# Gate transposes on VectorE, tile 0 in two pieces, and tile turns as identity matmuls among the V matmuls

### What is the reference?

```python
def ref(x, ...):                       # x: 4 x 2048 x 4096
    xn = layernorm(x)
    # attention: 32 query heads, 8 key/value heads, head size 128
    q, k, v = rope(xn @ wq + bq), rope(xn @ wk + bk), xn @ wv + bv
    s = softmax(q @ k.T / sqrt(128)) @ v
    # gate: dense layer plus 8 rank-16 experts, weighted by a sparsemax router
    weights = sparsemax(xn @ W_router.T + b_router)
    h = einsum('bsd,edr->bser', xn, lora_A)
    f = xn @ W_base.T + b_base + einsum('bser,bse,ero->bso', h, weights, lora_B)
    return x + s * silu(f)
```

### What was edited?

Gate: the DMA transpose on the SyncE queue goes. After `gate_y`, VectorE turns the block itself: one transpose, which turns 32x32 blocks in place, and 16 copies of 32 partitions by 128 elements that put the blocks where they belong, with drains between.

First stage: the load of tile 0 is cut into two halves of columns with a semaphore each; the identity and the norm constant come in f32 over the SyncE queue and are cast by VectorE; VectorE normalises each tile in two halves. Tiles 0 to 4 are turned as before, with the V pieces of tiles 0 to 3 in another order. Tiles 5 to 15 are turned by plain matmuls on the identity into f32 PSUM, in eight parts of four, which stand between the V matmuls of the tile ahead, from its ninth on; ScalarE copies eight parts of 128x512 f32 in place of four of 128x1024 bf16. The load of tile t+3 still waits for the end of the turn of tile t.

```diff
+def turned(t):
+    return 4 * (t + 1) if t < 5 else 20 + 8 * (t - 4)
...
-            x_load(0)
-            e.dma_start(out=c_id[:], in_=i128).then_inc(s_id, 16)
-            e.dma_start(out=c_m32[:], in_=m32).then_inc(s_m32, 16)
+            x_load(0)                # two halves of 2048 columns, s_xp[0][q]
...
             for t in range(3, NT):
-                e.wait_ge(s_tr, 4 * (t - 2))
+                e.wait_ge(s_tr, turned(t - 3))
                 x_load(t)
...
-                    e.dma_start_transpose(out=ych[g % 4].rearrange("p (t c) -> p t c", c=128), in_=yfeat).then_inc(s_yt, 16)
...
-                e.tensor_scalar(x, x, rsd, nmr, ALU.mult, ALU.add).then_inc(s_xn, 1)
+                e.tensor_scalar(x[:, :2048], x[:, :2048], rsd, nmr, ALU.mult, ALU.add).then_inc(s_xn, 1)
+                e.tensor_scalar(x[:, 2048:], x[:, 2048:], rsd, nmr, ALU.mult, ALU.add).then_inc(s_xn, 1)
...
             def gate_y(g):
                 e.wait_ge(s_t, g + 1)
-                if g >= 1:
-                    e.wait_ge(s_yt, 16 * g)
                 e.scalar_tensor_tensor(out=yfeat, in0=tbuf, scalar=1.0, in1=ubuf,
                                        op0=ALU.add, op1=ALU.mult).then_inc(s_y, 1)
+                e.drain()
+                e.transpose(yblk, yfeat)
+                e.drain()
+                y5 = yblk.rearrange("p (k r j) -> p k r j", k=4, r=4)
+                y4 = ych[g % 4].rearrange("p (k c) -> p k c", c=128)
+                for q in range(4):
+                    for r in range(4):
+                        e.tensor_copy(y4[32 * r:32 * r + 32, :, 32 * q:32 * q + 32], y5[32 * q:32 * q + 32, :, r, :])
+                e.drain()
...
                 e.activation(sdv, mv[:, 1:2], AF.Sqrt, bias=c_eps[:], scale=1.0).then_inc(s_sd, 1)
                 tb, c0 = t // 4, 128 * (t % 4)
-                for i in range(4):
+                for i in range(8 if t >= 5 else 0):
+                    e.wait_ge(s_tr, turned(t - 1) + i + 1)
+                    e.copy(xn4[:, tb, 4 * i:4 * i + 4, c0:c0 + 128],
+                           bank[i % 4][:].rearrange("p (fc c) -> p fc c", c=128)).then_inc(s_tev, 1)
+                for i in range(4 if t < 5 else 0):
...
+            def turn_part(t, i):
+                e.wait_ge(s_xn, 2 * t + i // 4 + 1)
+                e.wait_ge(s_tev, turned(t - 1) + i - 3)
+                for j in range(4):
+                    fc = 4 * i + j
+                    mm = e.matmul(bank[i % 4][:, 128 * j:128 * j + 128], xs[t % 3][:, 128 * fc:128 * fc + 128], c_id[:],
+                                  start=True, stop=True)
+                mm.then_inc(s_tr, 1)
+
             def value(t, k, n):
-                e.wait_ge(s_tev, 4 * t + 4)
...
                 for fc in range(32):
+                    if t < 5 and fc % 8 == 0:
+                        e.wait_ge(s_tev, 4 * t + fc // 8 + 1)
+                    if t >= 5 and fc % 4 == 0:
+                        e.wait_ge(s_tev, turned(t - 1) + fc // 4 + 1)
                     mm = e.matmul(bank[4 + t % 4][:, 128 * k:128 * (k + n)], tile_of(t)[:, fc, :],
                                   wv4[:, k:k + n, fc, :], start=fc == 0, stop=fc == 31)
+                    if n == 4 and t + 1 < NT and fc >= 8 and fc % 3 == 2:
+                        turn_part(t + 1, (fc - 8) // 3)
...
             for t in range(4, NT):
-                if t + 1 < NT:
-                    turn(t + 1)
                 value(t, 0, 4)
```

More of the change, by code:

```diff
@@ L18 @@
 NT = 16
+NPT = 1
 RSC = 0.08838834764831843
@@ L172, in build_nc @@
         ych = [b16(36352 + 1024 * i, 512) for i in range(4)]
-        turned, wide, wideT = b16(44544, 512), f32(45568, 32), f32(45696, 32)
+        turnd, wide, wideT = b16(44544, 512), f32(45568, 32), f32(45696, 32)
         ubuf, tbuf, prod = f32(40448, 512), f32(42496, 512), f32(44544, 512)
@@ L176, in build_nc @@
         yfeat = b16(50688, 512)
+        yblk = turnd
         hwT = b16(51712, 2048)
@@ L186, in build_nc @@
         sdv, rsd, nmr = f32(60616, 1), f32(60620, 1), f32(60624, 1)
+        id32, m32f = f32(61440, 128), f32(61952, 128)
         htok = b16(59904, 2048)
@@ L196, in build_nc @@
         s_x = [sem("s_x0"), sem("s_x1"), sem("s_x2")]
+        s_xp = [[sem(f"s_xp{t}_{q}") for q in range(2)] for t in range(NPT)]
         s_wv = [sem(f"s_wv{i}") for i in range(4)]
@@ L200, in build_nc @@
         s_out = [sem("s_out0"), sem("s_out1")]
-        s_yt = sem("s_yt")
         s_tr, s_v, s_lg, s_fill, s_s, s_av = sem("s_tr"), sem("s_v"), sem("s_lg"), sem("s_fill"), sem("s_s"), sem("s_av")
@@ L209, in build_nc @@
         s_sd, s_tev, s_exp, s_sq, s_t, s_hwT = sem("s_sd"), sem("s_tev"), sem("s_exp"), sem("s_sq"), sem("s_t"), sem("s_hwT")
-        s_ini, s_var, s_xn, s_vadd, s_lev, s_hw = sem("s_ini"), sem("s_var"), sem("s_xn"), sem("s_vadd"), sem("s_lev"), sem("s_hw")
+        s_ini, s_idc, s_mc, s_var, s_xn, s_vadd, s_lev, s_hw = sem("s_ini"), sem("s_idc"), sem("s_mc"), sem("s_var"), sem("s_xn"), sem("s_vadd"), sem("s_lev"), sem("s_hw")
         s_rope, s_nmax, s_bq, s_y, s_avf, s_res = sem("s_rope"), sem("s_nmax"), sem("s_bq"), sem("s_y"), sem("s_avf"), sem("s_res")
@@ L220, in x_load @@
             def x_load(t):
-                e.dma_start(out=xs[t % 3], in_=xb[128 * t:128 * t + 128, :]).then_inc(s_x[t % 3], 16)
+                if t < NPT:
+                    for q in range(2):
+                        e.dma_start(out=xs[t % 3][:, 2048 * q:2048 * q + 2048],
+                                    in_=xb[128 * t:128 * t + 128, 2048 * q:2048 * q + 2048]).then_inc(s_xp[t][q], 16)
+                else:
+                    e.dma_start(out=xs[t % 3], in_=xb[128 * t:128 * t + 128, :]).then_inc(s_x[t % 3], 16)
             def wv_load(k):
@@ L238, in _ @@
                     wv_load(t - 1)
-            e.wait_ge(s_tr, 4 * NT)
+            e.wait_ge(s_tr, turned(NT - 1))
             e.dma_start(out=law3.rearrange("p fc c -> p (fc c)"), in_=law).then_inc(s_law, 16)
@@ L264, in _ @@
         def _(e):
+            e.dma_start(out=id32, in_=i128).then_inc(s_id, 16)
+            e.wait_ge(s_tr, 12)
+            e.dma_start(out=m32f, in_=m32).then_inc(s_m32, 16)
             e.dma_start(out=c_bq[:], in_=bq2).then_inc(s_cst, 16)
@@ L275, in _ @@
                 n = st - PRO
-                for g in GATE_Y.get(st, ()):
-                    e.wait_ge(s_y, g + 1)
-                    if g >= 1:
-                        e.wait_ge(s_yt, 16 * g)
-                    if g >= 4:
-                        e.wait_ge(s_avf, g - 3)
-                    e.dma_start_transpose(out=ych[g % 4].rearrange("p (t c) -> p t c", c=128), in_=yfeat).then_inc(s_yt, 16)
                 if n % 16 == 1 and 1 < n <= 64 * NH + 1:
@@ L305, in vadd @@
                                 bvrow.rearrange("p (k c) -> p k c", c=128), ALU.add).then_inc(s_vadd, 1)
+            e.wait_ge(s_id, 16)
+            e.tensor_copy(c_id[:], id32).then_inc(s_idc, 1)
             for t in range(NT):
                 x = xs[t % 3]
-                e.wait_ge(s_x[t % 3], 16 * (t // 3 + 1))
+                if t >= NPT:
+                    e.wait_ge(s_x[t % 3], 16 * (t // 3 + (1 if t % 3 else 0)))
                 for i in range(8):
+                    if t < NPT and i % 4 == 0:
+                        e.wait_ge(s_xp[t][i // 4], 16)
                     e.bn_stats(bst[:, 6 * i:6 * i + 6], x[:, 512 * i:512 * i + 512])
@@ L318, in _ @@
                 e.drain()
-                e.tensor_scalar(x, x, rsd, nmr, ALU.mult, ALU.add).then_inc(s_xn, 1)
+                e.tensor_scalar(x[:, :2048], x[:, :2048], rsd, nmr, ALU.mult, ALU.add).then_inc(s_xn, 1)
+                e.tensor_scalar(x[:, 2048:], x[:, 2048:], rsd, nmr, ALU.mult, ALU.add).then_inc(s_xn, 1)
                 if t == 4:
+                    e.wait_ge(s_m32, 16)
+                    e.tensor_copy(c_m32[:], m32f).then_inc(s_mc, 1)
                     vadd(0)
@@ L368, in finish @@
             def finish(u):
-                h, b = u // 4, u % 4
+                b = u % 4
                 e.wait_ge(s_av, 16 * (u + 1))
-                e.wait_ge(s_yt, 16 * (GATE_OF[(h, b)] + 1))
                 e.wait_ge(s_xl[u % 2], 16 * (u // 2 + 1))
@@ L421, in norm_part @@
                     e.wait_ge(s_nrm, r - 1)
-                e.transpose(turned, qsw)
+                e.transpose(turnd, qsw)
                 e.drain()
                 with nc.allow_low_precision(reason="quarter sums of the squares in the norm bound, as the squares"):
-                    e.reduce_sum(part[:, 16 * (r % 2):16 * (r % 2) + 16], turned.rearrange("p (b j) -> p b j", j=32),
+                    e.reduce_sum(part[:, 16 * (r % 2):16 * (r % 2) + 16], turnd.rearrange("p (b j) -> p b j", j=32),
                                  axis=AX).then_inc(s_prt, 1)
@@ L545, in turn @@
                 if t == 0:
-                    e.wait_ge(s_id, 16)
-                e.wait_ge(s_xn, t + 1)
+                    e.wait_ge(s_idc, 1)
                 for i in range(4):
```

(20 more changed lines are left out.)

### Where does the old version spend its time?

How to read it: one execution, slowest core, us unless ns; L and a number is a source line. 1 busy time by engine, 2 the same in 40 slices (tenths; PEclk the granted TensorE clock), 3 DMA queues, 4 the chain that set the end, 5 groups by cost and what they waited for, 6 DMA issues and landing times.

```text
span 1692.7 us, 35001 instructions; the slowest of 8 cores (1690.3 to 1692.7 us)
## 1 busy us (share of the span) xinstructions
PE 1647.1 (97%) x11808; PEld 924.9 (55%) x11808; DVE 689.8 (41%) x1836; ACT 892.6 (53%) x1333; POOL 87.1 (5%) x193
## 2 busy tenths in 40 slices
PE   2899999999999999999999999999999999999998
PEld 2755754555555555555555555555555555555555
DVE  4688265242443333333524242424424242424242
ACT  2344014554556565644556565544556565656566
POOL 1000000000000000000000000000000000000000
PEclk9999999999999999999999999999999999999999
DMA  9965612222222222222222323232232222232311
GB/s 149 159 107 94 110 25 38 61 55 51 48 58 58 58 58 58 58 51 52 56 58 48 69 47 65 52 80 46 49 61 55 61 55 61 55 61 55 61 33 45
DMA packets 62923, 106.62 MB, mean 63 GB/s; under 512 B 38688, under 2 KB 38688, under 8 KB 55456
## 3 DMA queue, kind: packets, MB, share of 16 engines
q0 software_dynamic: 8784, 62.13, 22.4%
q1 hardware_dynamic: 53968, 42.24, 9.1%
HBM read 141.32 MB, written 16.78 MB: 93 GB/s over the span
## 4 chain that ended last, share of the span: by engine, by line
PE 92%; DMA 4%; DVE 2%; issue 1%; DVEq 0%; POOL 0%; ACT 0%; ACTq 0%; POOLq 0%
PE pb L626 31%; PE pb L622 27%; PE pb L638 14%; PE pb L654 13%; PE pb L563 5%; DMA ar<-wvp 2%; PE pb L601 2%; DMA ar<-xb 2%; PE pb L554 1%; DVE ar L311 0%; DVE ar L422 0%; DVE part L425 0%; DVE ar L366 0%; DVE ar L399 0%; ACT ar L511 0%
## 5 line engine op out<-in xcount | busy, mean ns | idle before, releaser
L511 ACT ACTIVATE ar<-pb,cneg 128x512 bf16<-128x512 f32 x1024 | 701.4, 687 | 585.3 <-PE pb L654 578.7
L626 PE MATMUL pb<-xnt,ar 128*128 128x512 bf16 x2560 | 636.8, 379 | 0.0
L622 PE MATMUL pb<-xnt,ar 128*128 128x512 bf16 x2048 | 527.3, 379 | 0.0
L638 PEld LDWEIGHTS pb<-vt,ar 128*128 128x128 bf16 x4096 | 301.1, 98 | 202.3 <-issue 1.3
L654 PE MATMUL pb<-ar 128*128 128x512 bf16 x1024 | 388.0, 379 | 0.5 <-ACT ar L511 0.5
L626 PEld LDWEIGHTS pb<-xnt,ar 128*128 128x128 bf16 x2560 | 249.9, 98 | 248.4
L638 PE MATMUL pb<-vt,ar 128*128 128x129 bf16 x4096 | 378.5, 220 | 0.4 <-ACT ar L511 0.4
L622 PEld LDWEIGHTS pb<-xnt,ar 128*128 128x128 bf16 x2048 | 200.4, 98 | 191.7
L563 PE MATMUL pb<-ar,xnt 128*128 128x128 bf16 (+1 forms) x896 | 118.9, 295 | 12.8 <-DMA ar<-wvp 8.7
L422 DVE STREAM_TRANSPOSE ar<-ar 128x512 bf16<-128x512 bf16 x80 | 56.9, 711 | 156.7 <-ACT ar L533 156.2
L375 DVE RECIPROCAL rz<-pb 128x2 f32<-128x2 f32 x128 | 15.2, 160 | 255.8 <-PE pb L638 255.8
(11 more groups left out here) (68 smaller groups left out, 671.2 us busy)
## 6 DMA issues: line engine op xcount, KB each, us to landing
ar<-wblk POOLq DMA_DIRECT2D x36, 1056.0 KB, 10.6
ar<-xb POOLq DMA_DIRECT2D x16, 1024.0 KB, 11.0
ar<-xr SPq DMA_DIRECT2D x64, 256.0 KB, 2.7
out<-ar SPq DMA_DIRECT2D x64, 256.0 KB, 2.0
ar<-wvp POOLq DMA_DIRECT2D x4, 1024.0 KB, 29.7
ar<-law POOLq DMA_DIRECT2D x1, 1088.0 KB, 9.8
ar<-ar SPq DMA_TRANSPOSE x64, 2.7
ar<-cosf POOLq DMA_DIRECT2D x1, 512.0 KB, 15.9
```

The lines of the kernel that those rows point to most:

```text
L511: e.activation(exps[n % 4], bank[n % 3][:], AF.Exp, bias=cneg[:, u % 8:u % 8 + 1], scale=RSC).then_inc(s_exp, 1)
L622: mm = e.matmul(ps[:], wt[:, 128 * j:128 * j + 128], xn4[:, b, j, :] if j < 32 else hwT[:, 512 * b:512 * b + 512], start=j == 0, stop=j == 32)
L626: mm = e.matmul(ps[:], wt[:, 128 * j:128 * j + 128], xn4[:, b, j, :], start=j == 0, stop=j == 31)
L638: mm = e.matmul(bank[3 + k // 2][:, 256 * (k % 2):256 * (k % 2) + 129], exps[m % 4][:, 128 * k:128 * k + 128], vt4[:, i, u // 16, 0:129], ...
```

### What were the times without the change?

| | before |
|---|---|
| time, median of 3 runs | 1719.66 us (1693.69 to 1720.64) |
| time of the profiled execution | 1694.6 us |
| its span, slowest core | 1692.7 us (cores 1690.3 to 1692.7) |
| TensorE matmul busy | 1647.1 us (97%) |
| VectorE busy | 689.8 us (41%) |
| ScalarE busy | 892.6 us (53%) |
| transposing DMAs | 64, median 2.7 us from issue to landing |

### What did the forecast say?

The prediction took the first stage as bound by loads until tile 5 (74.7 us), then TensorE, which was also always busy in attention. 1694.6 - 2.6 + 2 - 1 = 1693 us; it predicted 1692 us, range 1684 to 1720 us.

### What happened to the run time?

New time over old: 1.0163, so slower.

| | before | after |
|---|---|---|
| time, median of four runs each | 1718.70 us (1693.69 to 1720.64) | 1728.18 us (1727.63 to 1728.95) |
| ratio to before, 95% interval | | 1.0163 [1.0088, 1.0238] |
| time of the profiled execution | 1694.6 us | 1727.63 us |
| spans of its cores | 1690.3 to 1692.7 us | 1707.7 to 1726.1 us |
| VectorE busy | 689.8 us (41%) | 928.6 us (54%) |

All ratios leave disturbed runs out, and the medians keep them (except in the last row of the experiments' table), which in the experiments shifts a median by at most 0.6 us. Beside other runs of the kernel before, which took 1694.77 us, the same changed kernel later took 1713.53 us, a ratio of 1.0109 [1.0091, 1.0127].

A forecast was written before the change was run, and what follows sets the result against it.

The forecast's parts named there:

- The loads through tile 5 are as many bytes as before, so their landing moves by a microsecond at most.: First stage: loads through tile 5, which bound it until 74.7 us, would land at most a microsecond differently.
- The head start of 2.6 us: First stage, tile 5: V matmuls of tile 4 go ahead of its turn, half a normalisation suffices; saves 1.9 plus 0.7 us.
- Two microseconds of stalls from the interleaving: First stage: VectorE has little room, ScalarE's square root stands behind eight copies; 0.2 us for each of ten tiles.
- Nothing from the gate: Attention: gate turns add 3.6 us per gate, 231 us in all, to VectorE, idle half the time; nothing on the end.
- The strongest way to slower: Attention: VectorE's 3.6 us block delays finish or norm sums, TensorE waits 0.7 us per gate; 1738 us (slower by over 2%: 0.07).
- The sum: Whole kernel: 1694.6 - 2.6 + 2 - 1 = 1693 us, no change; 1692 us was predicted.

The follow-up runs named there:

- the last row of the experiments' table: The kernel before with only its five small constant loads made to wait for the turn of tile 2: 1705.5 us (two runs), ratio 1.0065.

### Why was the prediction wrong?

The prediction was 1692 us and no change, within 1684 to 1720 us; the kernel took 1728.18 us. The measured time has two parts above that. About 15 us came with a granted clock of 0.81 on some cores and are not shown to come from the change (the point on the clock below); without them the changed kernel took 1713.53 us, which is inside the range. The other 18.5 us, by which it was slower than the kernel before beside it (1694.77 us), are what the change costs.

The main cause of the 18.5 us, with 8 to 11 of them, is a part of the change that the prediction passed over and that the printed lines of the diff do not show: five small loads of constants, which the kernel before issues at the start, are issued after the turn of tile 2, at 43 to 45 us, into full DMA engines. The last of them, the broadcast of the V bias, landed 39.4 us after its issue, at 85 us. VectorE stood idle for 19.85 us in front of it, with the statistics of tile 5 behind, and the turn of tile 5 came 10 us later than before. Put into the kernel before by itself, this delay costs 11 us (ratio 1.0065); with the loads issued early again, the changed kernel went from 1713.53 to 1705.16 us (ratio 1.0109 to 1.0056).

- *"The loads through tile 5 are as many bytes as before, so their landing moves by a microsecond at most."* This is the step that failed. The prediction took the load of tile 5 for the last wait of the first stage, put nothing for any other load, and did not ask what VectorE would be doing by then. Tile 5 in fact landed at 70.1 us, 4.6 us earlier than before, and lay ready for 15 us while VectorE waited for the bias, which landed at 84.9 us. So the microsecond was off the harmless way; what was wrong is the path, whose last wait went from the load of tile 5 to that of the bias.
- *The head start of 2.6 us* (V matmuls of tile 4 ahead of the turn of tile 5, and half a normalisation) is partly there, and is outweighed by the next point. Nine V matmuls of tile 4, 1.9 us, did run ahead of that turn. From the start of the turn of tile 5 to the router matmuls it took 109.71 us in the changed kernel with no core at 0.81, and 104.18 us with tiles 5 to 15 turned ahead of the V matmuls again. That is 5.5 us more, where the longer tiles and the wait for the router's weights make 7.3 us; the 1.8 us between them fit the nine matmuls. The turn itself did not start earlier: with the five loads issued early it started at 84.09 us, against 82.72 us before. VectorE's first sum of V waits until 75.95 us for TensorE, where before it ran at 72.16 us, and the statistics of tile 5 stand behind it, so that the first half of the tile was normalised at 83.67 us.
- *Two microseconds of stalls from the interleaving*: the mechanism was right and the term, which was set and not worked out, too small. The square root does stand behind the eight copies, and a tile took 9.05 us in place of 8.70 us, 3.5 us for ten tiles. What was left out is the end of the stage: the router's weights come later, TensorE waited 2.1 to 4.5 us for them, and the router matmuls took 1.8 to 2.9 us longer after the wait, where the granted clock fell to 0.50 for some 3 us. With tiles 5 to 15 turned ahead of the V matmuls again, and nothing else put back, the kernel took 1707.07 us in place of 1713.53 us: 6.5 us for the interleaving, the head start taken off.
- *Nothing from the gate*: right. 16 copies of 186 ns were forecast as 0.18 us each, and with the DMA transposes put back the time was 1713.30 us, against 1713.53 us, with some 3 us of uncertainty on each. In the trace of the changed kernel TensorE waited once, 0.9 us, for VectorE to take the finished sums out of PSUM; before, never.
- *The strongest way to slower*, TensorE waiting for VectorE at the gates, was therefore not what happened; TensorE waited for VectorE at tile 5.
- *The clock* had no term. In the profiled execution six of the eight cores had a granted clock of 0.81 from 60 us at the latest to the end of the V stage, about 210 us, where TensorE waited for the router's weights (0.55 to 0.71 from 80 to 100 us, after the wait for the bias); from 240 us on it was at 1.00. On such a core a tile took 10.50 us, and the router matmuls began at 218.66 us, 18.1 us later than on a core at 1.00; the spans differ by 18.4 us. This is what lifts 1713 us to 1728 us. The other three timed runs had two or four cores with the same low mean clock, and only those cores had the long spans. It is not shown to come from the change: the same kernel took 1713.53 us elsewhere with no core at 0.81, and the kernel before, in the comparison in which the changed one took 1728 us, took 1718 to 1721 us in three of four runs, of which no profile was kept.
- *The sum* also takes off 1 us without naming what for, and gives 1693 us where 1692 us was forecast; neither matters beside the points above.

With the loads issued early and the turns ahead of the V matmuls again, 1697.73 us and a ratio of 1.0016 are left, 2.7 us above before. The later first sum of V accounts for most of it by the trace, since the router matmuls start at 190.70 us there, against 188.75 us before; the order of the V pieces, the halves of tile 0 and the gate were not parted further, and what brings the clock of 0.81 stays open.

### What carries over to other kernels?

A small load that joins full DMA engines can land very late: the broadcast of the V bias took 39.4 us here, and 16.3 us when it was issued at the start. Before moving a load behind a wait, look at the DMA share at its new place and at everything that stands behind the instruction that waits for it, since an engine that works in order passes the wait on to work that does not need the load. Read a diff for what it moves in time as well as for what it adds, and cost each moved line. Work that is spread among other work ends later than in one block ahead of it, so ask what starts only when it is over (here the load of the router's weights).

### What did the runs show of the hardware that was not expected?

Small loads on one queue landed one after another while another queue kept the engines full: the first three, of 2 to 8 KB in 128 rows, 6.0 and 6.4 us apart. An estimate from the trace comes near: the bulk queue moved 13.40 MB in 1,972 packets, 6.8 KB each, which at some 168 GB/s over 16 engines is 0.65 us; 128 rows over 16 engines are 8 turns, 5.2 us if each turn lets one bulk packet by. It does not explain the fourth load, of 4 KB, which landed 1.1 us after the third. The Trainium skill, DMA: Bandwidth & Descriptors, section Queues, rings and completion order, says that each engine goes round the queues that have work and switches only between packets; the landings of the first three loads agree with that, and no run here shows the turns themselves.

The granted clock of 0.81 came in pairs of cores. In the profiled execution cores 0 to 3, 6 and 7 had it and cores 4 and 5, on the same die as 6 and 7, did not; in two other timed runs only one pair (2 and 3, or 0 and 1) shows the lower mean, 0.975 to 0.977. The Trainium skill, TensorE: Matmul & The Clock Gate, Part 1, gives 13/16 (81.2%) as a third state of this clock and says that it takes a whole die; the figure agrees with the trace, and the whole die does not.
